# Order of VectorE's one-hots in a message stage, a forget gate without products at step 0, and root and normalisation by halves

## The chip, the cores and the metric

The kernel runs on one core of a Trainium2 chip. The metric is the time of one execution on the device in microseconds. The engines are TensorE (PE; its weight loads are shown as PEld), VectorE (DVE), ScalarE (ACT), GpSimd (POOL), which also issues the gathers, and SyncE (SP), which issues other DMAs.

## The reference

Two graph layers on 512 nodes with 128 features and 16896 edges, whose list the first layer cuts into 512 sequences of 33 neighbours. The first layer runs an LSTM over the 33 gathered neighbours of all nodes, twice (two convolutions), the second sums messages of three relations along the edges:

```python
def _lstm_last(seq, wih, whh, bih, bhh):          # seq: 33 steps of [512, 128]
    def step(carry, x_t):
        h, c = carry                              # both zero at step 0
        g = x_t @ wih.T + h @ whh.T + b
        i, f, gg, o = jnp.split(g, 4, axis=-1)
        c = sigmoid(f) * c + sigmoid(i) * tanh(gg)
        h = sigmoid(o) * tanh(c)
        return ((h, c), None)
...
def _sage_conv(x, src, ...):
    return _lstm_last(x[src] ...) @ wl.T + bl + x @ wr.T
...
x = layernorm(x + sage_conv2(relu(sage_conv1(x))))
hr = einsum('ni,rio->rno', x, weight)             # 3 relations
h = segment_sum(hr[edge_type, src] * edge_weight[:, None], dst, 512)
out = layernorm(x + relu(h))
```

At step 0 the cell is zero, so the forget gate multiplies nothing.

## The kernel before

Every engine has its own program, written out by hand, and semaphores tie them together. An engine carries out its instructions in the order of its program, so an instruction that waits holds up all that stand behind it.

**The recurrent stage** (two layers l of 33 steps t). The 512 nodes are handled as two halves h of 256. The four gates of a half lie in two PSUM banks: `BANKS[0]` holds the input and forget gates, `BANKS[1]` the cell and output gates. The rows of most steps are gathered by POOL from a table in HBM (line 517) and turned by PE into the gates' banks (line 1203); steps 0, 1, 2, 12 and half of 21 are instead computed by PE from one-hots (`gathered_part`, line 1133: for each gate three products of 128x128 by 128x256, high by high, low by high, high by low). `first_gates` does step 0 with no recurrent part. ACT reads only the input gate of `BANKS[0]` at step 0 (`biased_i_f`, line 596), and DVE makes the cell from it (line 875). The recurrent products are at line 1210.

**The message stage.** The 132 tiles of 128 edges are handled in 12 blocks c, all but the first and last with 12 tiles. `PE_TILES` gives how many of a block's tiles PE does by one-hots (6, 5, 4, 5, 4, 5, 4, 5, 4, 5, 5, 4); for the others POOL gathers finished messages (line 528), which ACT scales (line 732). A block is summed in two groups of six tiles (block 0 in one, the last in 4 and 2), numbered k through all blocks. For each block:

- PE picks the source rows (`pick`, line 1397), ACT copies them (`take_picked`, line 714), PE multiplies them by the three relations' weights (`multiply`, line 1413, three products a tile).
- ACT copies relation 0 of each tile, scaled, to `msg_full` (line 728); DVE adds relations 1 and 2 (`add_relation`, line 1065, two instructions a tile).
- ACT rounds the group to half precision (`msg_hi`, line 741), for the first group of a block only when all of the block's additions are done; DVE subtracts to get the rest (`msg_lo`, line 1083, one instruction a group).
- DVE builds a 128x512 one-hot of the destination for each tile (`build_dst`, line 1055; the trace calls the buffer `rows`).
- PE adds the group to one PSUM bank, transposed: six products with `msg_hi`, then six with `msg_lo` (`add_messages`, line 1427).

PE's order is: `pick(c+1)`, messages of the first group of c, `multiply(c+1)`, messages of the second group of c. Buffers for four groups (`AHEAD`) lie between DVE and PE; `msg_full` has two.

DVE's order before: for a first group all additions of the block, then the one-hots of the next group, then `msg_lo`; for a second group the one-hots of the next group, then `msg_lo`. ACT's order: for a first group the copies of relation 0 and an edge row or two, then `msg_hi`; for a second group three edge rows, `take_picked` of the next block, three edge rows, `msg_hi`. ACT starts a group only when the `msg_lo` of the group two before is done.

`pick(1)` reuses banks of block 0's six products, so its second half waits for all of block 0's additions.

**The end.** PE writes the residual x2 into `sum_bank` (`add_residual`, line 1421, four products in single precision, each two passes) before the last blocks' messages. After the last message ACT takes the relu of the sum by halves (`aggT`, line 748), PE turns it back onto the residual (line 1453), DVE counts mean and variance by halves (lines 1005, 1010), ACT takes one square root for all (`norm_std`, line 685), DVE one reciprocal (line 1014) and four normalisations (line 1022); SP stores the first half of the output, ACT the second.

Of the kernel before, what the change touches and what calls it, by code (L numbers as in the profile page):

```python
# [31 lines left out]
ALU = mybir.AluOpType  # L32
# [22 lines left out]
def build_program(nc, x, src, rel, turned_x, direct_rows, step_columns, src_cols, rel_cols, dst_cols, norm_cols,  # L55
# [55 lines left out]
    with ExitStack() as ctx:  # L111
# [422 lines left out]
        def _(act):  # L534
# [215 lines left out]
            norm_std(4 * K + 1)  # L750
# [3 lines left out]
        def _(dve):  # L754
# [265 lines left out]
            def normalise(dest, ready):  # L1020
                for k in range(K):
                    dve.tensor_scalar(dest[:, k, :], summed(k), mean_var[:, k, 0:1], rstd[:, k:k + 1],
                                      op0=ALU.subtract, op1=ALU.mult).then_inc(ready, 1)
# [44 lines left out]

            build_dst(*groups()[0])
            build_dst(*groups()[1], slice(0, GR // 2))  # L1070
            for k, c, first, end in groups():
                if first == 0:
                    add_relation(c, k, 0, 1)
                    for n in range(1, PE_TILES[c]):
                        add_relation(c, k, n, 1)
                        add_relation(c, k, n - 1, 2)
                    add_relation(c, k, PE_TILES[c] - 1, 2)
                if k + 1 < len(groups()):
                    build_dst(*groups()[k + 1], slice(GR // 2 if k == 0 else 0, None))
                if 4 <= k < 4 + K:  # L1080
                    build_pick(2, k - 4)
                dve.wait_ge(msg_hi_ready, k + 1)
                dve.tensor_tensor(msg_lo[:, k % AHEAD, 0:end - first, :], msg_full[:, k % 2, 0:end - first, :],
                                  msg_hi[:, k % AHEAD, 0:end - first, :], ALU.subtract).then_inc(msg_lo_ready, 1)
# [6 lines left out]
            deviation(1)  # L1091
            normalise(result, result_ready)

        @block.tensor
        def _(pe):
# [53 lines left out]
            def first_gates(l):  # L1149

                for h in range(2):
# [11 lines left out]
                    gathered_part(l, 0, h, BANKS[0], True).then_inc(gates0[h], 1)  # L1163
# [253 lines left out]
            def add_residual():  # L1417

                pe.wait_ge(relations_added, PE_FIRST[BLOCKS - 1])
                for n in range(K):  # L1420
                    pe.matmul(sum_bank[n // 2][:, n % 2 * P:(n % 2 + 1) * P], ident[:, :], x2[:, n, :], start=(n % 2 == 0),
                              stop=False, skip_group_check=True)
# [12 lines left out]
            for k, c, first, end in groups():  # L1435
                if c + 1 < BLOCKS:
                    if first == 0:
                        pick(c + 1)
                    else:
                        multiply(c + 1)  # L1440
                        if c + 2 == BLOCKS:
                            add_residual()
# [5 lines left out]
                if c == 0:  # L1448
                    multiply(1)
            for h in range(2):  # L1450
# [54 lines left out]
```

## Time and profile before

| what | value |
|---|---|
| median of 3 runs | 459.4 us (458.7 to 459.98) |
| the profiled execution | 459.97 us, span 458.2 us |
| PE busy | 446.4 us (97%) |
| DVE busy | 395.3 us (86%) |
| ACT busy | 325.2 us (71%) |
| POOL busy | 309.3 us (68%) |
| chain that ended last | PE 90%, DVE 5%, ACT 3% |
| granted clock of PE | 0.999 |

Busy time is the time that an engine's instructions took; a busy PE is not PE at its peak. The chain that ended last is followed back from the last instruction, at each step to what released it. In a timeline, a row is one instruction or several alike that follow each other: its start from the span's start in us, how long from the start of the first to the end of the last, engine, line, operation with output and inputs, number; in brackets the idle time before it and who ended that. Neighbouring instructions overlap: a start is often earlier than the end of the row before it, and ends of PE's matmuls are modelled. A releaser named in brackets is inferred.

### The profile page before, as it was taken

To read this page: it belongs to the slowest core of one execution; us is meant where nothing else is said; L and a number is where in the kernel's file an instruction comes from. 1 tells how busy PE (TensorE), PEld (TensorE's weight loads), DVE (VectorE), ACT (ScalarE), POOL (GpSimd) and SP (SyncE) were. 2 spreads that over 40 slices of the span, in tenths; PEclk is the share of its full clock that TensorE was granted. 3 is DMA by queue.
4 is the path that set the end of the run, shared out by engine and by line. 5 is a ranking of instruction groups with operands and counts; after the bars stand their busy time and mean duration, and the time that the engine had idled before them with its cause. 6 is when DMAs were issued, how large, how long until landed. Compare 5 with 4: busy or idle time off the path is not lost.

```text
span 458.2 us, 9632 instructions
## 1 busy us (share of the span) xinstructions
PE 446.4 (97%) x3471; PEld 347.6 (76%) x3471; DVE 395.3 (86%) x1113; ACT 325.2 (71%) x830; POOL 309.3 (68%) x322
## 2 busy tenths in 40 slices
PE   8999999999999899999999999999999999999995
PEld 3789888889888775888888888889875455555562
DVE  5699999999999885899989998999987998887783
ACT  3788867777777664777768777777765877777762
POOL 6677777777777712777777777777307777777750
PEclk9999999999999999999999999999999999999999
DMA  5877777777777723777777777777411221121110
GB/s 166 267 222 205 221 226 200 215 225 229 222 217 218 223 88 121 204 207 204 211 206 203 208 210 203 203 209 210 123 70 46 54 52 49 50 54 50 49 42 23
DMA packets 28505, 73.37 MB, mean 160 GB/s; under 512 B 6827, under 2 KB 10723, under 8 KB 28458
## 3 DMA queue, kind: packets, MB, share of 16 engines
q0 software_dynamic: 20928, 65.29, 50.2%
q1 hardware_dynamic: 6442, 6.54, 4.6%
q10 hardware_dynamic: 1088, 0.92, 0.6%
q8 instruction: 28, 0.46, 0.4%
q14 instruction: 19, 0.16, 0.1%
HBM read 69.57 MB, written 3.16 MB: 159 GB/s over the span
## 4 chain that ended last, share of the span: by engine, by line
PE 90%; DVE 5%; ACT 3%; issue 1%; DVEq 0%
PE gates L1210 27%; PE gates L1203 15%; PE work L1427 12%; PE work L1210 8%; PE work L1203 5%; PE gates L1397 4%; PE gates L1133 4%; PE work L1413 3%; PE gates L1413 3%; PE work L1120 2%; PE gates L1103 1%; ACT act_if L596 1%; PE work L1110 1%; DVE prod_fc L885 1%; PE work L1397 1%
## 5 line engine op out<-in xcount | busy, mean ns | idle before, releaser
L517 POOL DMA_INDIRECT rows<-gate_table,src_steps x228 | 223.8, 981 | 88.1 <-issue 66.1
L528 POOL DMA_INDIRECT edge_rows<-msg_table,msg_index x76 | 76.1, 1001 | 41.5 <-DMA msg_table<-table_sb 18.7
L590 ACT ACTIVATE act_if<-gates 128x512 f32<-128x512 f32 x114 | 68.2, 598 | 48.0 <-PE gates L1210 47.9
L1210 PE MATMUL gates<-h_hi,whh_hi 128*128 128x256 f16 x396 | 100.8, 274 | 0.4
L1210 PE MATMUL gates<-h_hi,whh_lo 128*128 128x256 f16 x396 | 100.3, 273 | 0.0
L1203 PE MATMUL gates<-ident,rows 128*128 128x128 f32 x692 | 94.5, 273 | 3.1 <-issue 2.6
L1210 PE MATMUL gates<-h_lo,whh_hi 128*128 128x256 f16 x396 | 85.6, 274 | 0.4 <-DVE h_lo L869 0.4
L1203 PEld LDWEIGHTS gates<-ident,rows 128*128 128x128 f32 x692 | 78.9, 141 | 5.7 <-issue 3.6
L869 DVE TENSOR_TENSOR h_lo<-h_full,h_hi 128x256 f16<-128x256 f32 x128 | 54.1, 423 | 11.7 <-ACT h_hi L586 1.4
L885 DVE TENSOR_TENSOR prod_fc<-act_if,cell 128x256 f32<-128x256 f32 x128 | 54.7, 427 | 10.3 <-ACT act_if L590 4.5
L582 ACT ACTIVATE tanh_c<-cell 128x256 f32<-128x256 f32 x132 | 55.2, 418 | 3.2 <-DVE cell L875 1.7
L856 DVE SCALAR_TENSOR_TENSOR h_full<-act_o,tanh_c 128x256 f32<-128x256 f32 x132 | 55.2, 418 | 1.4 <-ACT tanh_c L582 1.4
L893 DVE TENSOR_TENSOR cell<-prod_ig,prod_fc 128x256 f32<-128x256 f32 x128 | 54.0, 422 | 2.2
L887 DVE TENSOR_TENSOR prod_ig<-act_if,act_g 128x256 f32<-128x256 f32 x128 | 53.4, 417 | 0.1
L1210 PEld LDWEIGHTS gates<-h_hi,whh_hi 128*128 128x128 f16 x396 | 38.7, 98 | 9.7 <-ACT h_hi L586 1.5
L602 ACT ACTIVATE act_g<-gates 128x256 f32<-128x256 f32 x114 | 43.1, 378 | 0.2
L608 ACT ACTIVATE act_o<-work 128x256 f32<-128x256 f32 x110 | 42.8, 389 | 0.0
L1210 PEld LDWEIGHTS gates<-h_lo,whh_hi 128*128 128x128 f16 x396 | 34.0, 98 | 10.9 <-DVE h_lo L869 0.8
L1210 PEld LDWEIGHTS gates<-h_hi,whh_lo 128*128 128x128 f16 x396 | 38.8, 98 | 4.5
L1203 PE MATMUL work<-ident,rows 128*128 128x128 f32 x220 | 42.0, 273 | 0.0
L586 ACT ACTIVATE h_hi<-h_full 128x256 f16<-128x256 f32 x64 | 26.7, 417 | 20.1 <-DVE h_full L856 20.1
L1055 DVE TENSOR_SCALAR rows<-node_iota,dst_f 128x512 f16<-128x512 f16 x132 | 39.8, 368 | 0.0
(184 smaller groups left out, 798.1 us busy)
## 6 DMA issues: line engine op xcount, KB each, us to landing
rows<-gate_table,src_steps POOLq DMA_INDIRECT x228, 3.8
gate_table<-rows SPq DMA_DIRECT2D x8, 256.0 KB, 2.0
edge_rows<-msg_table,msg_index POOLq DMA_INDIRECT x76, 2.5
code<-code_table SPq DMA_DIRECT2D x6, 160.0 KB, 4.3
msg_table<-table_sb SPq DMA_DIRECT2D x4, 192.0 KB, 1.9
code<-code_table SPq DMA_DIRECT2D x5, 128.0 KB, 4.3
whhT<-turned_whh SPq DMA_DIRECT2D x2, 256.0 KB, 3.9
wihT<-turned_wih ACTq DMA_DIRECT2D x1, 256.0 KB, 2.9
```

The lines of the kernel that those rows point to most:

```text
L517: pool.indirect_dma_start(rows[:, j * K + k, :], None, gate_table[l], bass.IndirectOffsetOnAxis(src_steps[:, t, k:k + 1], axis=0)).then_in ...
L528: pool.indirect_dma_start(edge_rows[:, c % 2, n, :], None, msg_rows, bass.IndirectOffsetOnAxis(msg_index[:, pool_first(c) + n:pool_first(c ...
L582: act.activation(tanh_c[:, h, :], cell[:, h, :], ACT.Tanh).then_inc(tanh_ready[h], 1)
L590: act.activation(act_if[:, h, :], gates[:, h, 0, :], ACT.Sigmoid, scale=1 / G_SCALE).then_inc(if_ready[h], 1)
L856: dve.scalar_tensor_tensor(h_full[:, h, :], act_o[:, h, :], H_SCALE, tanh_c[:, h, :], op0=ALU.mult, op1=ALU.mult).then_inc(h_full_ready[h], 1)
L869: dve.tensor_tensor(h_lo[:, h, :], h_full[:, h, :], h_hi[:, h, :], ALU.subtract).then_inc(h_lo_ready[h], 1)
L885: dve.tensor_tensor(prod_fc[:, h, :], act_if[:, h, HN:], cell[:, h, :], ALU.mult)
L887: dve.tensor_tensor(prod_ig[:, h, :], act_if[:, h, 0:HN], act_g[:, h, :], ALU.mult).then_inc(ig_ready[h], 1)
L893: dve.tensor_tensor(cell[:, h, :], prod_ig[:, h, :], prod_fc[:, h, :], ALU.add).then_inc(c_ready[h], 1)
L1203: pe.matmul(gate_place(t, h, gate)[:, k * P:(k + 1) * P], rows[:, j * K + 2 * h + k, gate * P:(gate + 1) * P], ident[:, :], is_transpose=True,
L1210: mm = pe.matmul(gate_place(t, h, gate), w[:, gate * P:(gate + 1) * P], state[:, h, :], start=False, stop=last and gate == wanted[-1], ski ...
L1427: mm = pe.matmul(work[:, 1, :], part[:, k % AHEAD, m, :], dst_onehot[k % AHEAD * GR + m], start=False, stop=False, skip_group_check=True)
```

## The change

- `first_gates` does the input gate only in `BANKS[0]` at step 0 of both layers.
- In the message stage DVE's one-hots move. In a first group (blocks 0 and 2 to 11) the one-hots of the next group alternate with the block's last relation additions, one behind each, so that the last addition comes behind all of them. In a first group of blocks 2 to 10 `msg_lo` is made in three pieces of two tiles, with the one-hots of the group after the next between and behind them (two, one, the rest); the second group then builds nothing. Block 1 keeps its order.
- The residual is added by halves: the second half before the messages of the last block, the first half behind the last message.
- At the end ACT's square root, DVE's reciprocal and the normalisations go by halves.

```diff
-            norm_std(4 * K + 1)
+            for h in range(2):
+                act.wait_ge(ln, 2 * K + 1 + 4 * (h + 1))
+                act.activation(std[:, 2 * h:2 * h + 2], mean_var[:, 2 * h:2 * h + 2, 1], ACT.Sqrt, bias=eps_col[:, :]
+                               ).then_inc(ln_std, 1)
             store_half(act, 1)
...
-            def normalise(dest, ready):
-                for k in range(K):
+            def normalise(dest, ready, chunks=range(K)):
+                for k in chunks:
...
+            def relations_of(c):
+
+                return ([(0, 1)] + [add for n in range(1, PE_TILES[c]) for add in ((n, 1), (n - 1, 2))]
+                        + [(PE_TILES[c] - 1, 2)])
+
+            def low_of_messages(k, first_tile, end_tile):
+
+                return dve.tensor_tensor(msg_lo[:, k % AHEAD, first_tile:end_tile, :],
+                                         msg_full[:, k % 2, first_tile:end_tile, :],
+                                         msg_hi[:, k % AHEAD, first_tile:end_tile, :], ALU.subtract)
+
+            def tiles_in(k):
+
+                return groups()[k][3] - groups()[k][2] if k < len(groups()) else 0
...
             for k, c, first, end in groups():
                 if first == 0:
-                    add_relation(c, k, 0, 1)
-                    for n in range(1, PE_TILES[c]):
-                        add_relation(c, k, n, 1)
-                        add_relation(c, k, n - 1, 2)
-                    add_relation(c, k, PE_TILES[c] - 1, 2)
-                if k + 1 < len(groups()):
-                    build_dst(*groups()[k + 1], slice(GR // 2 if k == 0 else 0, None))
+                    adds = relations_of(c)
+                    built = GR // 2 if k == 0 else 0
+                    gap = len(adds) - 1 - (tiles_in(k + 1) - built) if c != 1 else len(adds)
+                    for n, (tile, r) in enumerate(adds):
+                        add_relation(c, k, tile, r)
+                        if gap <= n and built < tiles_in(k + 1):
+                            build_dst(*groups()[k + 1], slice(built, built + 1))
+                            built += 1
+                    if c == 1:
+                        build_dst(*groups()[k + 1])
+                elif c == 1:
+                    build_dst(*groups()[k + 1])
                 if 4 <= k < 4 + K:
                     build_pick(2, k - 4)
                 dve.wait_ge(msg_hi_ready, k + 1)
-                dve.tensor_tensor(msg_lo[:, k % AHEAD, 0:end - first, :], msg_full[:, k % 2, 0:end - first, :],
-                                  msg_hi[:, k % AHEAD, 0:end - first, :], ALU.subtract).then_inc(msg_lo_ready, 1)
+                if first == 0 and c > 1 and k + 2 < len(groups()):
+                    build_next = groups()[k + 2]
+                    low_of_messages(k, 0, 2)
+                    build_dst(*build_next, slice(0, 2))
+                    low_of_messages(k, 2, 4)
+                    build_dst(*build_next, slice(2, 3))
+                    low_of_messages(k, 4, end - first).then_inc(msg_lo_ready, 1)
+                    build_dst(*build_next, slice(3, None))
+                else:
+                    low_of_messages(k, 0, end - first).then_inc(msg_lo_ready, 1)
...
-            deviation(1)
-            normalise(result, result_ready)
+            for h in range(2):
+                dve.wait_ge(ln_std, 2 + h)
+                link(dve.reciprocal(rstd[:, 2 * h:2 * h + 2], std[:, 2 * h:2 * h + 2]))
+                dve.wait_ge(ln, steps[0])
+                normalise(result, result_ready, range(2 * h, 2 * h + 2))
...
-                    gathered_part(l, 0, h, BANKS[0], True).then_inc(gates0[h], 1)
+                    gathered_part(l, 0, h, (GATE_I,), True).then_inc(gates0[h], 1)
...
-            def add_residual():
+            def add_residual(h):
 
                 pe.wait_ge(relations_added, PE_FIRST[BLOCKS - 1])
-                for n in range(K):
-                    pe.matmul(sum_bank[n // 2][:, n % 2 * P:(n % 2 + 1) * P], ident[:, :], x2[:, n, :], start=(n % 2 == 0),
+                for k in range(2):
+                    pe.matmul(sum_bank[h][:, k * P:(k + 1) * P], ident[:, :], x2[:, 2 * h + k, :], start=(k == 0),
                               stop=False, skip_group_check=True)
...
                     else:
                         multiply(c + 1)
-                        if c + 2 == BLOCKS:
-                            add_residual()
+                elif first == 0:
+                    add_residual(1)
...
                 add_messages(k, end - first, msg_lo).then_inc(msg_free, 1)
                 if c == 0:
                     multiply(1)
+            add_residual(0)
```

## Rows read from the trace of the kernel before

**Rows 1.** Busy us by window: length, PE, PEld, DVE, ACT, POOL, clock, DMA, GB/s.

```profile
346.00:451.40 105.40, 104.68 (x598) 58.02 (x596) 86.81 (x255) 73.55 (x172) 74.33 (x75) 1.00 0.19 48
```

**Rows 2.** Timeline of PE, block 3; columns: start us, busy us, engine, line, operation.

```profile
368.06 0.33 PE L1413 MATMUL gates<-rgcn_hi,picked 128*128 128x384 f16 x1
...
370.50 1.46 PE L1427 MATMUL work<-rows,msg_hi 128*128 128x512 f16 x6
...
374.83 1.46 PE L1427 MATMUL work<-rows,msg_hi 128*128 128x512 f16 x6
376.13 1.46 PE L1427 MATMUL work<-rows,msg_lo 128*128 128x512 f16 x6
377.43 0.33 PE L1413 MATMUL gates<-rgcn_hi,picked 128*128 128x384 f16 x1
```

**Rows 3.** Timeline of DVE: block 3, then single rows of later blocks.

```profile
370.68 1.37 DVE L1065 SCALAR_TENSOR_TENSOR msg_full<-work,pick_scale,msg_full 128x128 f32<-128x128 f32 x5
371.97 2.01 DVE L1055 TENSOR_SCALAR rows<-node_iota,dst_f 128x512 f16<-128x512 f16 x6
...
374.49 0.94 DVE L1083 TENSOR_TENSOR msg_lo<-msg_full,msg_hi 128x768 f16<-128x768 f32 x1
375.36 1.79 DVE L1055 TENSOR_SCALAR rows<-node_iota,dst_f 128x512 f16<-128x512 f16 x6
...
378.57 1.04 DVE L1065 SCALAR_TENSOR_TENSOR msg_full<-gates,pick_scale,msg_full 128x128 f32<-128x128 f32 x3
...
428.12 1.66 DVE L1055 TENSOR_SCALAR rows<-node_iota,dst_f 128x512 f16<-128x512 f16 x6
...
448.55 0.42 DVE L1083 TENSOR_TENSOR msg_lo<-msg_full,msg_hi 128x256 f16<-128x256 f32 x1 [0.40 <-ACT msg_hi L741]
```

**Rows 4.** Timeline of ACT: picks of block 2, block 3, picks of five tiles.

```profile
356.48 1.06 ACT L714 ACTIVATE picked<-gates 128x512 f16<-128x512 f32 x2
...
372.17 0.84 ACT L741 ACTIVATE msg_hi<-msg_full 128x768 f16<-128x768 f32 x1 [0.81 <-DVE msg_full L1065]
372.92 0.97 ACT L732 ACTIVATE msg_full<-edge_rows,norm_edges 128x128 f32<-128x128 f32 x3
...
375.53 0.97 ACT L732 ACTIVATE msg_full<-edge_rows,norm_edges 128x128 f32<-128x128 f32 x3
376.59 0.84 ACT L741 ACTIVATE msg_hi<-msg_full 128x768 f16<-128x768 f32 x1
...
383.46 1.47 ACT L714 ACTIVATE picked<-gates 128x768 f16<-128x768 f32 x2 [0.73 <-PE gates L1397]
```

**Rows 5.** Timeline of all engines, start of the message stage.

```profile
346.82 0.34 DVE L1065 SCALAR_TENSOR_TENSOR msg_full<-gates,pick_scale,msg_full 128x128 f32<-128x128 f32 x1
347.08 0.93 DVE L1055 TENSOR_SCALAR rows<-node_iota,dst_f 128x512 f16<-128x512 f16 x3
...
347.21 0.61 PE L1397 MATMUL gates<-pick_onehot,x_hi 128*128 128x256 f16 x4
```

**Rows 6.** Timeline of all engines, end of layer 0 and step 3 of layer 1.

```profile
161.95 0.96 POOL L517 DMA_INDIRECT rows<-gate_table,src_steps  x1 [0.30 <-issue]
...
165.74 1.06 PE L1203 MATMUL gates<-ident,rows 128*128 128x128 f32 x8 [0.29 <-issue]
...
196.67 0.42 ACT L586 ACTIVATE h_hi<-h_full 128x256 f16<-128x256 f32 x1 [0.23 <-DVE h_full L856]
...
197.15 0.28 PE L1210 MATMUL gates<-h_hi,whh_hi 128*128 128x256 f16 x1
```

**Rows 7.** Chain of waits (first row) and timeline, end of the kernel.

```profile
445.33 0.89 PE work L1421 x8
...
451.88 1.16 PE L1453 MATMUL work<-ident,aggT 128*128 128x128 f32 x8 [0.47 <-ACT aggT L748]
...
454.30 0.18 DVE L1014 RECIPROCAL rstd<-std 128x4 f32<-128x4 f32 x1 [0.36 <-ACT std L685]
454.51 1.37 DVE L1022 TENSOR_SCALAR result<-work,mean_var,rstd 128x128 f32<-128x128 f32 x4
```

## The prediction

> **What bounds the kernel now.** I read the page first: TensorE (PE) is busy 97% of the span and holds 90% of the chain that ended last. Then the busy time by stages: the message stage, 346.0 to 451.4 us, is where most of the change lies, and PE is busy 104.68 of its 105.40 us, VectorE (DVE) only 86.81 [rows 1]. That looks like a stage with DVE time to spare. But a busy share doesn't say whether DVE's results arrive in time, so the timelines of one block come next. Block 3 (five PE tiles) is the example; T is the start of its first product, 368.06.
>
> PE runs without a hole [rows 2]: 15 products 2.44 (0.163 each), the 12 message matmuls of the group before 2.59, the picking of block 4 (16 matmuls) 1.74 (0.109 each), then the high parts of the block's first group at T+6.77, the low parts at T+8.07, and block 4's products at T+9.37. A four-tile block has 12 products, 1.95, and a pick of five tiles, 8 x 0.163 + 8 x 0.109 = 2.17: high parts at T+1.95+2.59+2.17 = 6.71, low parts at T+8.01, length 9.30. The reader is to see how little the data precede this. DVE's ten relation additions end at T+3.99 (370.68+1.37) [rows 3], ScalarE's msg_hi runs 372.17 to 373.01, T+4.95 [rows 4]; **1.82** ahead of PE. msg_lo ends at 375.43, T+7.37 [rows 3]; **0.70** ahead. These two slacks decide the change.
>
> **Part by part. (a) One-hots among the additions.** Nothing is removed: six one-hots of the second group move from behind the block's additions to between them, and six of the next block's first group from the time of the second group to between and behind the pieces of msg_lo. Additions follow each other every 0.26 ((1.37-0.34)/4), one-hots every 0.29 ((1.79-0.34)/5), a piece of two tiles takes 0.42 by itself [rows 3] and about 0.34 when another follows (taking the same 0.08 of overlap as for the additions, an estimate). Alternation itself is not in this trace. Its bounds: six one-hots in 1.66 are 0.26 each, six in 2.01 are 0.335 each [rows 3]; a cost below nothing is excluded, since each one-hot occupies DVE in either order. I take 0.29, the row with most repeats.
>
> What waits behind the additions: msg_hi on ScalarE (it needs all of the block's additions), behind it in ScalarE's queue the edge rows, the taking of the picks and the next msg_hi, and behind that DVE's next msg_lo and additions. The walk of a **five-tile block**, additions starting at T+1.60 (where the block before leaves DVE, below): four additions 1.04, then six pairs of one-hot and addition; the last starts at 1.60+1.04+6x0.29+5x0.26 = 5.68, ends 6.02. msg_hi follows 0.10 later and takes 0.84 [rows 4]: 6.96; PE, ready at 6.77, starts at about 7.05: it waits 0.28. msg_lo in pieces: from 6.99, 0.34+2x0.29+0.34+0.29+0.42 = 1.97, ends 8.96; PE would want it at 7.05+1.30 = 8.35 and gets it at 9.00: it waits 0.65. Sum **0.93** a block. ScalarE goes on 0.75 after msg_hi's start [rows 4]: edge rows 6.87, picks 7.74 (0.97 less 0.10 overlap), 0.96 for four tiles (1.06 less 0.10), rows 8.70, second msg_hi 9.76 (1.06 after the rows began) to 10.60 [rows 4]. DVE's msg_lo takes 0.88 of its time (374.49 to 375.36, 0.87, by [rows 3]): the next additions start at 11.51, which is 1.2 into the next block (9.37+0.93 = 10.30), nearly as now (378.57 less 377.43 = 1.14) [rows 2, 3].
>
> A **four-tile block**: additions from 1.22, two limited by ScalarE's copies as now (second at 1.57), then six pairs: the last starts at 1.57+0.26+6x0.29+5x0.26 = 4.87, ends 5.21; msg_hi ends at 6.15, ahead of 6.71: no wait. msg_lo from 6.18 ends 8.15; wanted at 8.01, taken about 8.20: **0.20**. ScalarE: rows 6.06, picks of five tiles 1.37 (1.47 less 0.10) from 6.93, rows 8.30, msg_hi 9.36 to 10.20, DVE's additions 11.11: 1.6 into the next block (9.50). That closes the cycle.
>
> Sum: blocks 3, 5, 7, 10 at 0.93 = 3.72; block 9, whose successor's pick is longer by 0.43, only the low parts, 0.53; blocks 4, 6, 8 at 0.20 = 0.60; block 2, additions late by 0.2 as now, 0.32; block 11 has eight additions and two one-hots and stays ahead: 0; block 1 keeps its order. Together 5.17.
>
> Block 0: three one-hots move ahead of the last three additions, so these end 3x0.29 = 0.87 later than 347.16; PE's second half of pick(1) starts at 347.21 right behind them and everything up to block 2 follows from it [rows 5]. PE then waits about 0.8 more (msg_hi and the group's matmuls follow directly): **0.80**. The three one-hots were free before, under ScalarE's msg_hi; that cover is lost. Loss of (a): **5.97**.
>
> **(b) Step 0.** 12 products of 0.109, 1.31 of PE's time, go. In layer 0 the end is set by the gathers: PE's last step starts at 165.74, 3.8 after the last gather was issued at 161.95 in an unbroken queue [rows 6]; that queue starts on the table stores, ahead of these products, so PE only waits longer. In layer 1, h_hi of step 2 ends at 197.09 and PE's products of step 3 start at 197.15 [rows 6]; DVE's queue of picks and cells leads there and doesn't start on the removed products. I take 0.05; bounds 0 and 1.31.
>
> **(c) The end.** The residual's eight passes take 0.89 [rows 7]. Half stays on PE's path, half goes into the 0.47 in which PE waits for aggT [rows 7]: gain 0.44; if that cover were gone, 0. Normalising by halves takes the wait of 0.36 for std off the path (the first half's std is ready while DVE counts the second), and adds a second reciprocal, 0.21 to the next instruction [rows 7]: gain 0.15, and the output's last store moves with it. The first half's store leaves SP earlier; ScalarE's second std has only its own store behind it. The residual's one new wait is on additions long done.
>
> Sum: 5.97 - 0.05 - 0.44 - 0.15 = **+5.3**. The profiled execution took 459.97, 0.57 above the median 459.4: 465.3 by that execution, **464.7** as a median.
>
> Bounds by the price of a one-hot. At 0.26, nine fewer 0.03s per block: a five-tile block waits about 0.65, a four-tile one 0, block 9 0.26, block 2 0.05, block 0 0.7; 3.6, less 0.64: +3.0, 462.4. At 0.335: block 0 0.95, block 2 0.65, five-tile 1.23 (their additions then start at 1.49), four-tile 0.54, block 9 0.80; 8.9, less 0.64: +8.3, 467.7.
>
> **The rivals.** *DVE's idle time swallows the one-hots* (not slower). DVE is idle 18.6 us of the stage [rows 1]; if the one-hots fit into the gaps in which additions wait for ScalarE's copies, msg_lo stays ahead. It decides at the 0.70 slack of msg_lo: in the walk its end at T+8.96 would have to come down to 8.03, 0.10 for each of the nine one-hots ahead of it, which leaves 0.19 a one-hot. Then only (c) and (b) remain: 459.4 - 0.64 = 458.8. For it speaks the idle sum; against it five additions in 1.37, without gaps [rows 3]. If (b) also passed in full, 457.5.
>
> *Every one-hot costs its whole duration.* If alternation takes away the overlap between neighbours, a one-hot costs 0.335 and the time is 467.7, as worked out above; the six in 2.01 speak for it, the six in 1.66 and 1.79 against [rows 3]. The Trainium skill (VectorE: DVE Perf Modes, "The DRAIN you can't avoid") says that the next instruction on the Vector engine doesn't start until the pipe of the one before is empty, which is this rival's rule. The trace doesn't agree with it in the usual case, since one-hots start 0.29 apart where one lasts 0.34.
>
> *Only the first block and the five-tile low parts lose.* Where DVE starts its additions earlier than I walk, about half of the waits vanish: 0.8 + 4x0.3 - 0.64 = +1.4, 460.8.
>
> **How the numbers follow.** The forecast, 464.7 within 462.4 to 467.5, has 0.60; the whole-duration rival 0.09; the half loss 0.10; the swallowing rival 0.21, of which 0.12 with (b) or more passing. From these: slower by over 0.3% (1.4 us, about what a measurement of this kernel can tell from no change) 0.72, within it 0.16, faster 0.12. The range of 8 in 10 takes in 458.5 and 468.0, leaving out the 457.5 case and what would lie above the whole-duration one.
>
> **What would show it.** Right: in the profile after, PE waits on msg_lo and msg_hi (DVE and ScalarE named) in blocks 2 to 10, largest in odd blocks; block length some 10.3 and 9.5 by turns instead of 9.37 and 9.30; additions ending near T+6; pick(1)'s second half near 348.1; one-hots between additions 0.29 apart. Wrong: msg_hi still ended at T+5 or earlier, or PE's stage stayed 105 long. Of (b): last gather and PE's step 32 of layer 0 where they were. Of (c): the residual's second half between the last message matmul and aggT's, two std's, and the last chain shorter by 0.6.

## The result, and the profile after

The change is slower: 466.54 us median (465.23 to 468.07) against 459.81 (458.7 to 460.63) before, a ratio of 1.0148, 95% interval 1.0127 to 1.0169. Ratios, here and below, are taken over executions in the kernels' usual, faster state alone and are not the quotient of the two medians. The profiled execution took 465.86 us, its span is 463.6. The page and the window of [rows 1], after:

```profile
PE 446.5 (96%) x3459; PEld 344.8 (74%) x3459; DVE 396.9 (86%) x1132; ACT 322.9 (70%) x831; POOL 306.5 (66%) x322
...
PE 62%; DVE 17%; ACT 9%; POOL 5%; issue 4%; DMA 3%; ACTq 0%; DVEq 0%
```

```profile
346.00:451.40 105.40, 100.61 (x568) 53.74 (x566) 85.71 (x264) 69.33 (x167) 72.96 (x76) 1.00 0.19 48
```

PE works as long as before, but its share of the chain that ended last falls from 90% to 62%, and in the same window of the message stage it is busy 100.61 us instead of 104.68. PE's timeline in a four-tile block (block 4, T = 379.36), as in [rows 2]:

```profile
379.36 0.33 PE L1447 MATMUL gates<-rgcn_hi,picked 128*128 128x384 f16 x1
...
381.31 1.46 PE L1461 MATMUL work<-rows,msg_hi 128*128 128x512 f16 x6
382.61 1.46 PE L1461 MATMUL work<-rows,msg_lo 128*128 128x512 f16 x6
...
386.14 1.46 PE L1461 MATMUL work<-rows,msg_hi 128*128 128x512 f16 x6
388.06 1.47 PE L1461 MATMUL work<-rows,msg_lo 128*128 128x512 f16 x6 [0.47 <-DVE msg_lo L1079]
389.37 0.33 PE L1447 MATMUL gates<-rgcn_hi,picked 128*128 128x384 f16 x1
```

From high to low parts it is 1.92 us in the block's first group where the undisturbed second group has 1.30: PE stands 0.62 for `msg_lo`. Blocks 3 to 8 all show such a wait, and blocks 4 to 9 are 9.98 to 10.06 long (block 9, with its longer pick, at 0.27 of wait), not long and short by turns. DVE in the same block, as in [rows 3]:

```profile
381.20 0.56 DVE L1058 TENSOR_SCALAR rows<-node_iota,dst_f 128x512 f16<-128x512 f16 x1
381.68 0.33 DVE L1068 SCALAR_TENSOR_TENSOR msg_full<-gates,pick_scale,msg_full 128x128 f32<-128x128 f32 x1
381.94 0.34 DVE L1058 TENSOR_SCALAR rows<-node_iota,dst_f 128x512 f16<-128x512 f16 x1
...
382.46 0.55 DVE L1058 TENSOR_SCALAR rows<-node_iota,dst_f 128x512 f16<-128x512 f16 x1
...
383.71 0.55 DVE L1058 TENSOR_SCALAR rows<-node_iota,dst_f 128x512 f16<-128x512 f16 x1
...
384.69 0.34 DVE L1068 SCALAR_TENSOR_TENSOR msg_full<-work,pick_scale,msg_full 128x128 f32<-128x128 f32 x1
...
387.59 0.41 DVE L1079 TENSOR_TENSOR msg_lo<-msg_full,msg_hi 128x256 f16<-128x256 f32 x1
```

Three of the six one-hots last 0.55 instead of 0.34, and they start 1.25 us apart. The additions end at T+5.67, the third piece of `msg_lo` at T+8.64. GpSimd (POOL) issues gathers beside them:

```profile
380.70 0.94 POOL L528 DMA_INDIRECT edge_rows<-msg_table,msg_index  x1 [0.30 <-issue]
381.95 0.94 POOL L528 DMA_INDIRECT edge_rows<-msg_table,msg_index  x1 [0.30 <-issue]
383.19 0.95 POOL L528 DMA_INDIRECT edge_rows<-msg_table,msg_index  x1 [0.30 <-issue]
```

The chain that ended last (start, us, what) shows the way from the last addition into the next block:

```profile
384.77 0.27 DVE msg_full L1068
...
385.15 0.04 ACT msg_hi L741
385.19 0.71 issue
385.90 0.97 ACT msg_full L732 x3
386.87 1.17 ACT picked L714 x2
388.04 0.89 ACT msg_full L732 x3
...
389.01 0.85 ACT msg_hi L741
...
389.88 0.96 DVE msg_lo L1079
390.84 1.04 DVE msg_full L1068 x4
```

Additions, high parts, edge rows, taken picks, edge rows, the second high parts, the second low parts, the next block's additions: each follows the other without a gap. The 0.71 of "issue" is the time in which the first `msg_hi` itself runs (0.84 from 385.15). Next come the rows of after that belong to step 0, to the start of the message stage and to the end (all engines, in order of time):

```profile
161.54 0.95 POOL L517 DMA_INDIRECT rows<-gate_table,src_steps  x1 [0.30 <-issue]
165.88 1.06 PE L1237 MATMUL gates<-ident,rows 128*128 128x128 f32 x8 [0.79 <-issue]
...
337.57 1.13 PE L1407 MATMUL gates<-rgcn_centred,yT 128*128 128x384 f32 x3
...
456.98 0.61 PE L1455 MATMUL work<-x,ident 128*128 128x128 f32 x4
457.18 0.66 ACT L748 ACTIVATE aggT<-work 128x256 f32<-128x256 f32 x2 [1.96 <-PE work L1461]
...
459.37 0.30 DVE L1013 BATCH_NORM_AGGREGATE mean_var<-stats 128x2 f32<-128x6 f32 x2
459.59 0.13 DVE L1124 RECIPROCAL rstd<-std 128x2 f32<-128x2 f32 x1
459.75 0.73 DVE L1025 TENSOR_SCALAR result<-work,mean_var,rstd 128x128 f32<-128x128 f32 x2
460.40 0.15 DVE L1124 RECIPROCAL rstd<-std 128x2 f32<-128x2 f32 x1
460.59 0.73 DVE L1025 TENSOR_SCALAR result<-work,mean_var,rstd 128x128 f32<-128x128 f32 x2
```

The stage is entered (first projection, onto `rgcn_centred`) at 337.57, before at 337.47. Half of the residual, the four products at 456.98, lies beside `aggT`.

From that first projection to the end of the last normalise it takes 123.75 us, before 118.41: **+5.34**. I call this "the stage" below. It is made up of +0.78 up to block 2's first product (22.07 behind the projection instead of 21.29), **+5.28** of waits in blocks 2 to 10 (how much longer a block is than PE's own 9.30 or 9.37, and 9.79 in block 9), -0.44 for the residual (0.89 on PE's path before; after, one half of it, 0.44, ahead of the last block's messages, the other half beside `aggT`), and -0.30 for the normalisation (from `aggT` to the last normalise 4.14 instead of 4.44).

### The profile page after: what moved, and what is told of

It reads as the page before. It is cut to its first block, busy times and chain, and to the rows that moved or that the text cites. A ratio compares the mean times of both kernels' runs of the same rounds, so it can differ in the third digit from the quotient of the medians.

```text
span 463.6 us, 9628 instructions
## 1 busy us (share of the span) xinstructions
PE 446.5 (96%) x3459; PEld 344.8 (74%) x3459; DVE 396.9 (86%) x1132; ACT 322.9 (70%) x831; POOL 306.5 (66%) x322
## 4 chain that ended last, share of the span: by engine, by line
PE 62%; DVE 17%; ACT 9%; POOL 5%; issue 4%; DMA 3%; ACTq 0%; DVEq 0%
PE gates L1244 24%; PE gates L1237 13%; PE work L1244 7%; DVE msg_full L1068 6%; DVE rows L1058 4%; PE work L1237 4%; POOL rows L517 4%; PE work L1461 3%; PE gates L1167 2%; ACT msg_full L732 2%; DVE msg_lo L1079 2%; PE work L1154 2%; ACT msg_hi L741 2%; ACT picked L714 2%; PE gates L1447 1%
## 5 line engine op out<-in xcount | busy, mean ns | idle before, releaser
L528 POOL DMA_INDIRECT edge_rows<-msg_table,msg_index x76 | 73.6, 968 | 42.8 <-DMA msg_table<-table_sb 20.0
L1058 DVE TENSOR_SCALAR rows<-node_iota,dst_f 128x512 f16<-128x512 f16 x132 | 44.9, 366 | 0.0
```

Source lines behind the costliest of these rows:

```text
L528: pool.indirect_dma_start(edge_rows[:, c % 2, n, :], None, msg_rows, bass.IndirectOffsetOnAxis(msg_index[:, pool_first(c) + n:pool_first(c ...
L1058: dve.tensor_scalar(dst_onehot[k % AHEAD * GR + m - first], node_iota[:, :], dst_f[:, edge_column(c, m)], None, op0=ALU.is_equal).then_inc ...
```

## The experiments

The entry into the stage lies anywhere from 334.8 to 339.6 in the profiled executions, also of kernels that are alike up to there, so a change of one us is read from the stage and its waits rather than from the total time. "To block 2" is from the first projection to block 2's first product; waits are those of blocks 2 to 10, up to the messages of block 10's second group and without the residual. The kernels without gathers (e4, e6, e9, e10, e12) scale old rows in place of the gathered ones, so those edges' messages are missing from their result, while ScalarE's work stays as long.

| run | us (before beside it) | ratio, 95% interval | stage | to block 2 | waits |
|---|---|---|---|---|---|
| before | | | 118.41 | 21.29 | 0.0 |
| after | 466.54 (459.81) | 1.0148 (1.0127 to 1.0169) | 123.75 | 22.07 | 5.28 |
| e1 | 460.66 (461.47) | 0.9991 (0.9955 to 1.0027) | 119.12 | 21.47 | 0.50 |
| e2 | 463.24 (461.47) | 1.0045 (1.0014 to 1.0075) | 122.36 | 22.30 | 3.27 |
| e3 | 461.53 (461.47) | 1.0022 (0.9983 to 1.0062) | 118.44 | 21.09 | 0.95 |
| e4 | 463.73 (461.47) | 1.0053 (1.0019 to 1.0088) | 121.29 | 22.28 | 2.61 |
| e5 | 459.81 (459.63) | 0.9996 (0.9976 to 1.0015) | 119.45 | 21.29 | 0.67 |
| e6 | 460.12 (459.63) | 1.0002 (0.9984 to 1.0020) | 117.67 | 21.29 | 0.0 |
| e7 | 460.46 (459.63) | 1.0009 (0.9994 to 1.0023) | 119.20 | 22.09 | 0.0 |
| e8 | 460.71 (459.63) | 1.0038 (1.0007 to 1.0068) | 119.31 | 20.06 | 2.85 |
| e9 | 462.17 (459.47) | 1.0057 (1.0029 to 1.0085) | 121.15 | 22.08 | 2.28 |
| e10 | 459.89 (459.47) | 1.0021 (1.0002 to 1.0040) | 117.67 | 21.29 | 0.0 |
| e11 | 461.41 (461.69) | 0.9994 (0.9969 to 1.0018) | 119.87 | 21.88 | 1.59 |
| e12 | 459.57 (461.69) | 0.9950 (0.9913 to 0.9986) | 118.45 | 22.07 | 0.0 |

Two things in the totals lie outside the stage. Time less span is 1.8 to 1.95 us in the executions of before and of all kernels but four, and 2.1 to 2.3 in those four: after, e3, e4 and e10, the kernels with `msg_lo` in pieces (after and e2, and e4 and e9, differ in nothing else). So the pieces cost some 0.4 us that no row of the span shows; where it goes was not followed. And e12 is 0.5% faster than the before beside it with a stage as long as before's, so that difference is not the stage's.

**The parts alone.** e1 is the change with before's order on VectorE, `msg_lo` in one instruction again:

```diff
-                    adds = relations_of(c)
...
+                    add_relation(c, k, 0, 1)
...
+                if k + 1 < len(groups()):
+                    build_dst(*groups()[k + 1], slice(GR // 2 if k == 0 else 0, None))
```

> The changed kernel with VectorE's order of before in the message stage; step 0, the residual and the normalisation stay as changed. Theory (the order of the one-hots costs all of the loss, 5.3 us of waits in blocks 2 to 10 and 0.8 in block 0): 459.8 less 0.45 for the residual, 0.30 for the normalisation by halves and at most 0.1 for step 0: 459.0. Rival (part of the loss comes from the halves at the end or from step 0): 460 or more.

The loss is gone with the order, so the order is its cause. But the gain of the end does not show: the stage is 119.12, with 0.50 lost ahead of block 10's second group and some 0.7 in block 11. ScalarE now waits for gathered rows:

```profile
436.09 0.40 ACT L732 ACTIVATE msg_full<-edge_rows,norm_edges 128x128 f32<-128x128 f32 x1 [1.16 <-DMA edge_rows<-msg_table,msg_index]
446.18 0.40 ACT L732 ACTIVATE msg_full<-edge_rows,norm_edges 128x128 f32<-128x128 f32 x1 [1.58 <-DMA edge_rows<-msg_table,msg_index]
```

The first gather began 7.87 behind the first projection here, 6.46 before; the 76 gathers are some 1.25 apart, so such a delay stays for long. What it goes with, e5 shows.

e5 is step 0 alone:

```diff
-                    gathered_part(l, 0, h, BANKS[0], True).then_inc(gates0[h], 1)
+                    gathered_part(l, 0, h, (GATE_I,), True).then_inc(gates0[h], 1)
```

> The kernel before with one edit alone: step 0 of both layers leaves the forget gate's products out. Theory (the recurrent stage waits for the gathered rows, so two products less a layer only lengthen that wait): the message stage is entered within 1 us of before, 459.8 give or take 0.6, and the stage from its first projection to the last normalise stays 118.4. Rival (the products stood on the path): 1.31 us earlier, 458.5.

Time as before (0.9996); 1.31 us it does not bring. But the stage of this execution is 1.0 longer, and ScalarE waits 6.7 us in all for gathered rows (0.9 before). The first gather comes late again, 7.29 behind the projection, and this edit is the only difference from before. The gathers wait for four stores of the message table; from issue to landing these take longer. The page's line, before and e5:

```profile
msg_table<-table_sb SPq DMA_DIRECT2D x4, 192.0 KB, 1.9
msg_table<-table_sb SPq DMA_DIRECT2D x4, 192.0 KB, 2.4
```

The trace's DMA packets show what else moves there: a load of 16 KB of instructions starts 0.5 us behind the projection in before, ahead of the stores (issued from 1.5 on), and 3.3 behind it in e5, among them. The two kernels with step 0 as before (before, e7) are alike in this: load at 0.5, last store landed at 5.72, first gather at 6.46. All twelve kernels with the shorter step 0 have the load at 3.0 to 3.5, the last store at 6.4 to 7.1 and the first gather at 7.15 to 7.87. So the shorter program most likely moves the load onto the stores; no run moves the load alone.

e7 is block 0 alone:

```diff
+                        if k == 0 and n == 5:
+                            build_dst(*groups()[1], slice(4, 5))
                         add_relation(c, k, n - 1, 2)
+                        if k == 0 and n >= 4:
+                            build_dst(*groups()[1], slice(2 * n - 5, 2 * n - 4))
...
-                if k + 1 < len(groups()):
-                    build_dst(*groups()[k + 1], slice(GR // 2 if k == 0 else 0, None))
+                if 0 < k < len(groups()) - 1:
+                    build_dst(*groups()[k + 1])
```

> The kernel before with one edit alone: the three one-hots of the second half of the first group stand among block 0's last four additions instead of behind them. Theory (nothing hides block 0's additions, and a one-hot that starts between two of them takes its 0.26 to 0.27 us from them): the first product of block 2 comes 0.8 us later, 22.1 behind the first projection instead of 21.3; blocks 2 to 10 have no new wait; stage 119.2, time 460.6. Rival (VectorE waits for ScalarE between these additions, so one-hots fit in the gaps): 21.3 and 118.4.

To block 2 it takes 22.09 and the stage 119.20, as the theory had it; three one-hots cost 0.80, 0.27 each. DVE (first two rows) and PE, whose second half of pick(1) waits:

```profile
344.69 0.34 DVE L1055 TENSOR_SCALAR rows<-node_iota,dst_f 128x512 f16<-128x512 f16 x1
344.95 0.35 DVE L1065 SCALAR_TENSOR_TENSOR msg_full<-gates,pick_scale,msg_full 128x128 f32<-128x128 f32 x1
...
345.35 0.61 PE L1401 MATMUL gates<-pick_onehot,x_hi 128*128 128x256 f16 x4 [0.75 <-DVE msg_full L1065]
```

**Additions or low parts.** e2 is the change with `msg_lo` in one piece:

```diff
+                low_of_messages(k, 0, end - first).then_inc(msg_lo_ready, 1)
                 if first == 0 and c > 1 and k + 2 < len(groups()):
-                    build_next = groups()[k + 2]
-                    low_of_messages(k, 0, 2)
-                    build_dst(*build_next, slice(0, 2))
...
+                    build_dst(*groups()[k + 2])
```

> The changed kernel with msg_lo in one instruction directly behind msg_hi, and all six one-hots behind it. Theory (PE waits for msg_lo because one-hots stand inside it and because msg_hi is late): msg_lo then ends 0.96 after msg_hi instead of 2.0, ahead of PE; only 0.1 to 0.2 of a wait for msg_hi is left in each of nine blocks, and 0.8 in block 0. Waits of blocks 2 to 10 together about 1 instead of 5.3: 462.2. Rival (a one-hot among the additions is itself the cost, and the pieces are not): 465 or more.

The waits for `msg_lo` disappeared in blocks 3 to 10, but 3.27 us were left, all on `msg_hi`, 0.70 in the five-tile blocks 5, 7 and 10 and some 0.17 in four-tile blocks: neither the 1 of the theory nor the rival's loss of nearly all. ScalarE's timeline:

```profile
394.18 0.84 ACT L741 ACTIVATE msg_hi<-msg_full 128x768 f16<-128x768 f32 x1 [3.20 <-DVE msg_full L1068]
394.93 0.97 ACT L732 ACTIVATE msg_full<-edge_rows,norm_edges 128x128 f32<-128x128 f32 x3
395.80 1.06 ACT L714 ACTIVATE picked<-gates 128x512 f16<-128x512 f32 x2
396.76 0.98 ACT L732 ACTIVATE msg_full<-edge_rows,norm_edges 128x128 f32<-128x128 f32 x3
397.82 0.84 ACT L741 ACTIVATE msg_hi<-msg_full 128x768 f16<-128x768 f32 x1
...
403.65 0.84 ACT L741 ACTIVATE msg_hi<-msg_full 128x768 f16<-128x768 f32 x1 [2.80 <-DVE msg_full L1068]
```

ScalarE idles only while it waits for the additions and then works 3.6 us without a gap until the second `msg_hi` starts. So additions, high parts, edge rows, taken picks, edge rows, second high parts, second low parts and the next block's additions form a loop through two engines, and PE waits for it. The loop takes 19.5 a pair of blocks, PE's own work 18.67. My expectation had overlooked that the late first `msg_hi` makes the second one, the second `msg_lo` and so the next additions late (they start 1.8 to 2.0 into the block instead of 1.15).

e3 has the one-hots behind the additions and only the low parts in pieces:

```diff
-                    gap = len(adds) - 1 - (tiles_in(k + 1) - built) if c != 1 else len(adds)
+                    gap = len(adds)
...
+                    if k + 1 < len(groups()):
+                        build_dst(*groups()[k + 1], slice(built, None))
```

> The changed kernel with all additions of a block ahead of the one-hots (also in block 0); msg_lo stays in pieces with one-hots between and behind. Theory: msg_hi ends at T+5.0 as before, the six one-hots and the pieces end at T+7.7, 0.3 ahead of PE; where the picks of region 2 stand ahead of the pieces (blocks 3 and 4), they end at T+8.4 and PE waits about 0.35. Together 0.7 of waits, none in block 0: 459.8. Rival (the pieces cost by themselves, through more instructions): 462 or more.

Waits of 0.95, stage 118.44: interrupting the additions costs, interrupting the low parts hardly does while the additions come early. ScalarE waits 4.8 us for gathered rows in this run; e10 below leaves that out.

**The gathers.** e4 is the change without the gathers of blocks 3 to 11:

```diff
-            for c in range(BLOCKS):
+            for c in range(3):
                 for n in range(SIZES[c] - PE_TILES[c]):
```

> The changed kernel without the gathers of blocks 3 to 11 (GpSimd issues none; ScalarE scales the rows left in the buffers, so this part of the sum is left out of the computation). Theory (one-hots that take 0.55 instead of 0.34 are held up by GpSimd's gathers, three in each four-tile block): no such one-hot is left behind block 3, the four-tile blocks 4, 6 and 8 wait about 0.2 instead of 0.7, five-tile blocks 0.6 instead of 0.7: 464.8. Rival (the long one-hots come from alternation with additions): they stay, and so does the time, 466.5.

Four-tile blocks lose nothing (0.70 with the gathers, 0.2 expected without), five-tile blocks 0.6 (0.7), the waits fall from 5.28 to 2.61. DVE, block 4:

```profile
380.45 0.34 DVE L1058 TENSOR_SCALAR rows<-node_iota,dst_f 128x512 f16<-128x512 f16 x1
380.71 0.35 DVE L1068 SCALAR_TENSOR_TENSOR msg_full<-gates,pick_scale,msg_full 128x128 f32<-128x128 f32 x1
...
382.01 0.35 DVE L1058 TENSOR_SCALAR rows<-node_iota,dst_f 128x512 f16<-128x512 f16 x1
```

Behind block 3 no one-hot is long any more, and one-hot and addition follow each other every 0.26. So the one-hots of 0.55, 1.25 us apart like the gathers, are collisions with GpSimd's gathers. They are not new: 21 of the 132 one-hots last over 0.45 before, 13 after. Before, they stand behind the additions, where `msg_lo` has slack; after, among the additions. In block 4 of after each long one-hot starts 0.50 to 0.52 into a gather and ends 0.11 to 0.12 behind that gather's end (381.20 + 0.56 against 380.70 + 0.94), while the short ones between them start with a gather and are done well before it.

The Trainium skill (SBUF — State Buffer, "Who interferes with whom") says that VectorE's `tensor_scalar` in a mode with two ports and GpSimd lock each other out of a shared pair of ports, and that the first to issue keeps it for its whole instruction. The traces agree that one side is held up, a one-hot by up to 0.21; they do not show a gather holding VectorE up for its whole 0.94, as one-hots that start with a gather still take 0.34.

e6 is e1 without those gathers:

```diff
-            for c in range(BLOCKS):
+            for c in range(3):
```

> The change's end (residual and normalise by halves) and step 0, with before's order on VectorE; and the gathers of edge rows leave blocks 3 to 11 out, so the messages of those edges are computed from old rows (the work of the other engines stays as it was). Theory (with the end taken as by the change, GpSimd's gathers are the next thing that ends late): no wait of a product in blocks 2 to 10, ScalarE waits for no gathered row in the last blocks, and the stage from its first projection to the last normalise takes 118.41 - 0.45 - 0.30 = 117.7 instead of the 119.1 that it took with the gathers. Rival (something of the new end itself delays block 10 and the tail): the 0.5 us before block 11 stays, stage 118.4 to 119.1.

The stage takes 117.67 and has no wait: the new end is worth 0.74 of the stage, and what swallowed it in e1 are the gathers. In the time (1.0002) this gain does not show; the interval just reaches it.

**The loop.** e9 and e10 are e2 and e3 without the gathers, with the diff of e4 on top of theirs.

> As the run with the whole change but the low parts in one piece ahead of the one-hots; and the gathers of edge rows leave blocks 3 to 11 out, so the messages of those edges are computed from old rows. With the gathers its waits in blocks 2 to 10 were 3.3 us. Theory (one-hots that run beside gathers are lengthened, and these lengthened ones make the additions late enough to be felt): without gathers the waits of four-tile blocks are 0 to 0.1, of five-tile blocks 0.1 at most (six one-hots of 0.26 against a slack of 1.82 from the additions to the high parts leave next to nothing), 0.7 together with the last blocks. Rival (additions, high parts, edge rows and low parts form a loop between VectorE and ScalarE that is longer than a block by itself): 3.3 us, as with the gathers.

Waits of 2.28, neither the theory's 0.7 nor the rival's 3.3: the loop by itself makes five-tile blocks 0.5 to 0.6 late, two blocks take 9.30 + 9.92 = 19.22, and collisions added the other 1.0 in e2. My theory priced one block and forgot that its additions start 0.8 late (T+1.98 instead of 1.15).

> As the run with the whole change but the one-hots behind a block's additions, so only the pieces of the low parts alternate with one-hots; and the gathers of edge rows leave blocks 3 to 11 out, so the messages of those edges are computed from old rows. With the gathers its waits in blocks 2 to 10 were 0.95 us. Theory (pieces alone cost nothing as long as the additions come early, since the high parts are then 1.5 us early): waits 0.0 to 0.2 in blocks 2 to 10, and the stage from its first projection to the last normalise 117.5, with no loss in block 0. Rival (an interrupted low part is late by itself, some 0.5 us a five-tile block): 2.0 to 2.5 us.

No wait at all, stage 117.67, as in e6: without one-hots among the additions the loop has room, and pieces of the low parts cost nothing in the stage. Their 0.4 outside the span remains, and the time (1.0021) is no shorter than before.

e11 is e2 with the loop made shorter: ScalarE scales three edge rows of the second group while it waits for the additions.

```diff
+                    if first > 0 and m < GR // 2 and c + 1 < BLOCKS:
+                        continue
...
+                if first == 0 and 1 <= c and c + 1 < BLOCKS:
+                    act.wait_ge(msg_lo_ready, k)
+                    for m, (by_pe, n) in enumerate(tiles_of(c)[end:end + GR // 2]):
+                        act.wait_ge(edge_rows_in[c % 2][n], 16 * slot_fills(c, n))
+                        act.activation(msg_full[:, (k + 1) % 2, m, :], edge_rows[:, c % 2, n, :], ACT.Copy,
+                                       scale=norm_edges[:, edge_column(c, end + m)]).then_inc(rows_taken, 1)
```

> The change with the low parts in one piece ahead of the one-hots, as in the second run, and one edit more: in blocks 1 to 10 ScalarE scales the first three edge rows of the second group ahead of the first group's high parts, in the time in which it waits for the additions, and not behind them. Theory (additions, high parts, edge rows, taken picks, edge rows, high parts, low parts and the next additions form a loop through VectorE and ScalarE, two blocks of it 19.53 us long against TensorE's 18.67; three edge rows are 0.87 of it in each block): the loop falls to 17.8 a pair of blocks, so the products no longer wait on it, 3.3 us of waits become 0 to 0.5 unless the gathers, whose rows are now wanted earlier, are late; stage 119.1 to 119.6 from 122.4, time 460 to 461. Rival (the lengthened one-hots alone make the high parts late): waits of 0.4 to 0.7 in every five-tile block stay, 122.4.

The waits fall from 3.27 to 1.59 and the stage by 2.5 to 119.87; the total is that of before (0.9994). The theory had 0 to 0.5: in the blocks that still wait, additions with collided one-hots take up to 5.0 us (block 5; 4.4 in e12), and ScalarE waits 3.1 us for gathered rows. e12 is the same without those gathers, with the diff of e4:

> The same, and the gathers of edge rows leave blocks 3 to 11 out, so the messages of those edges are computed from old rows. Without the edge rows ahead this took 19.22 us a pair of blocks and its waits were 2.28. Theory (the loop): 19.22 - 1.74 = 17.5 is less than TensorE's 18.67, no wait at all in blocks 2 to 9 and at most 0.1 in block 10, stage 118.5 to 118.9. Rival (six one-hots among the additions are more than the slack of the high parts): 0.5 in each five-tile block as before, stage 121.1.

```profile
402.05 0.97 ACT L742 ACTIVATE msg_full<-edge_rows,norm_edges 128x128 f32<-128x128 f32 x3
404.19 0.84 ACT L749 ACTIVATE msg_hi<-msg_full 128x768 f16<-128x768 f32 x1 [1.17 <-DVE msg_full L1076]
...
407.52 0.84 ACT L749 ACTIVATE msg_hi<-msg_full 128x768 f16<-128x768 f32 x1
```

ScalarE's three edge rows (L742) now lie ahead of `msg_hi`, and every wait is gone (9.30 and 9.37 a block), with all six one-hots still among the additions. From e9 it differs by nothing but the place of the edge rows, so e9's 2.28 were the loop.

**A version meant to beat both.** e8 is e1 with TensorE's `multiply(1)` ahead of block 0's messages (and ScalarE's copies of block 1's picks ahead of block 0's `msg_hi`, not shown):

```diff
                     if first == 0:
                         pick(c + 1)
-                    else:
+                    if first > 0 or c == 0:
                         multiply(c + 1)
...
-                if c == 0:
-                    multiply(1)
```

> A version that may beat both: before's order on VectorE, the end by halves and step 0 as in the change, and TensorE multiplies block 1's picked rows ahead of adding block 0's messages, not behind (ScalarE takes block 1's picked rows ahead of block 0's high parts). In the kernel before TensorE stood 0.25, 0.32 and 0.15 us in block 1 and some 0.3 ahead of it. Theory (block 1's own chain bounds the start): the first product of block 2 comes about 1 us earlier, 20.3 behind the first projection. From there the gathers decide, as in the run with before's order and the new end: if they keep their pace, about 0.5 to 1.5 us of it is lost in the last blocks, stage 117 to 118, time 458 to 459. Rival (TensorE then waits for picked rows ahead of block 1's products instead): 21.3 and no gain.

Block 2 comes 1.23 earlier, and 2.85 are lost again in blocks 3 to 9, for ScalarE waits 12.7 us for gathered rows, whose first gather begins 0.75 later than before (7.21). The gathers of this run, grouped by line:

```profile
L528 POOL DMA_INDIRECT edge_rows<-msg_table,msg_index x76 | 77.8, 1023 | 42.3 <-issue 20.4 <-DMA msg_table<-table_sb 19.4 <-ACT msg_full L732 2.4
```

They are busy 77.8 us, after the change 73.6. It is 0.4% slower than before instead of faster, and no complete kernel here beat before. All that were to gain (e1, e8, e11) carry the shorter step 0 and with it the late first gather; the new end with step 0 as before was not run.

## Why the prediction was right, and where it was not

- **Direction and sum.** Predicted +5.3 by its own execution, the stage grew by 5.34; the median, 466.54, is 1.8 above the 464.7 forecast and within its own range. Of the 6.7 between the medians, 5.9 is in the two profiled executions (459.97 and 465.86): the stage, and some 0.4 outside the span, a cost of the `msg_lo` pieces that the prediction did not have. The other 0.8 is how far these two executions lie from their medians, one above and one below.
- **Block 0, 0.80:** 0.78, and 0.80 alone (e7). Held.
- **Five-tile block, 0.93:** 0.69 in blocks 5 and 7 (0.80 in block 3, 0.51 in block 10). The one-hots cost 0.25 and not 0.29 (additions from T+1.40 to 5.73, 1.49 longer than before for six), so `msg_hi` ends at T+6.68, just ahead of PE's 6.77, and the 0.28 for it is 0.07. The 0.65 for `msg_lo` came as 0.62.
- **Four-tile block, 0.20: the step that failed.** It was 0.68 to 0.71. The walk had the additions end at T+5.21; they end at 5.66 to 5.67, since three one-hots collide with gathers (5.06 in e4, without them). That a gather could lengthen a one-hot was not priced. The six one-hots in 2.01 [rows 3], which I read as a spread of prices, were the sign of it: in e6, without gathers, six take 1.65 to 1.66. The row of 1.79 that gave 0.29 holds one collision too (0.48 from 376.42), and beside the row of 1.66 at 428.12 [rows 3] it is the gather that is held up, lasting 1.67 instead of 0.94. Without gathers e4 gave 0.60, 0 and 0.04 for five-tile, four-tile and block 2, where the lower bound at 0.26 a one-hot said 0.65, 0 and 0.05: the walk was right, its price of 0.29 a little dear, and what it lacked was the collisions.
- **5.17 for blocks 2 to 10:** 5.28. That the sum fits is luck, as two errors cancelled: the five-tile blocks 3, 5, 7 and 10 cost 2.69 instead of 3.72 and block 9 0.27 instead of 0.53, the four-tile blocks 2.08 instead of 0.60.
- **The alternating block lengths** (10.3 and 9.5) did not come: 10.06 and 9.99. The length of a pair, 19.80 as walked, is 20.05.
- **Step 0, 0.05:** the stage is entered at 337.57 instead of 337.47, and e5 shows no change of the time. PE's step at 165.88 comes after the last gather at 161.54 as before [rows 6]. What the bounds of 0 and 1.31 left out is that the edit can cost: with it the gathers of the message stage start 0.7 to 1.4 later. In the profiled execution of the changed kernel ScalarE waits for no gathered row, so its loss is none of that.
- **The end.** Residual 0.44: as measured. Normalisation 0.15: 0.30. From the start of the second half's `mean_var` to the first reciprocal it is 0.22 us instead of 0.67 (453.63 to 454.30 before): 0.45 saved, not the 0.36 that shows as idle. The second reciprocal costs 0.20 as priced, and the first, for two columns, is 0.05 shorter.
- **The rivals.** That DVE's idle time swallows the one-hots fell: e7 loses 0.80 in block 0 and e9 2.28 even without gathers. So did the half loss of 1.4, as three quarters of the five-tile waits came and the four-tile ones came beyond. That each one-hot costs its whole duration fell as a rule: where nothing collides, one-hot and addition start 0.26 apart though they last 0.34 to 0.35.

## What to carry to other kernels

An engine with 18 us of idle time in a stage may still have none in the loop that feeds the bound: walk the loop through every engine's queue until it closes on the next block, and compare its length with the bound's. Work moved into such a loop costs its full time, and it is best put into a neighbour's idle time on the same loop (the edge rows of e11). What runs beside it on GpSimd belongs to its price. And an edit that only shortens a program may move an instruction load onto transfers that a later stage waits for.

## What the runs showed of the hardware

- A one-hot on VectorE (128x512, half precision) beside GpSimd's gathers lasts up to 0.56 us instead of 0.34; additions next to it stay at 0.34 to 0.35. It depends on when it starts: in all traces here, each of the 216 one-hots that start 0.25 to 0.44 ahead of the end of a running gather ends 0.11 to 0.12 behind that end; the 544 that start earlier or later in a gather take 0.34 to 0.36.
- In other cases the gather is the longer one. With one-hots in rows of six the 76 gathers take 76.1 to 77.8 us (before, e1, e5, e7, e8; single ones up to 1.91 instead of 0.94), with one-hots among the additions and the pieces 73.6 (after), with some of each 75.1 to 76.5 (e2, e3, e11).
- The first gather of the message stage starts 0.73 to 0.74 behind the landing of the table's last store, and that landing goes with a load of 16 KB of instructions: 5.72 behind the projection with the load at 0.5 (before, e7), 6.4 to 7.1 with the load at 3.0 to 3.5 (the twelve others). Where the gathers are late, ScalarE waits for gathered rows later on (e1, e5, e8).
